# Re-ordered engine loops, a prologue split into steps and four places for expert weights in a recurrent-attention and expert kernel

### Which function is being tuned?

```python
xn = layernorm(x)                                    # x: (2, 512, 256)
q, k, v = (silu(conv4(xn @ W)) for W in (Wq, Wk, Wv))  # 16 heads of 128
g = -exp(A_log) * softplus(xn @ Wfa @ Wfb + dt_bias)
beta = sigmoid(xn @ Wb)
q, k = l2norm(q) * 128 ** -0.5, l2norm(k)
for t in range(512):                                 # one state S (128 x 128) a head
    S = S * exp(g[t])[:, None]
    u = (v[t] - k[t] @ S) * beta[t]
    S = S + outer(k[t], u)
    o[t] = q[t] @ S
s = (rmsnorm(o) * sigmoid(xn @ Wga @ Wgb)) @ Wo
W = top-8 softmax of xn @ gate_w.T over 64 experts   # routing weights
f = sum over experts of (silu(gate) * up * W) @ down + sigmoid(xn @ sg) * shared expert
out = x + s * silu(f)
```

### What was edited?

The steps of the prologue behind the first projection (gate, router, shared expert, beta, routing) become steps of the loops with a semaphore each. The expert units get a table that says in which round each part runs, four places for their weights instead of two, and a ring of three for their hidden values. Their routing weights are broadcast unit by unit (two transfers of 64 KB each) into four places. The bodies of the loops of all four compute engines are put into a new order. The diff is cut; the step functions that are not shown keep what they compute.

```diff
         xT = sb("xT", P, KT, SEQ)
         fa = sb("fa", P, SEQ)
         ga = sb("ga", P, TAIL)
-        wbc = sb("wbc", P, PAIRS, TAIL)
+        wbc = sb("wbc", P, UNIT_SLOTS, PPU, TAIL)
         f_shared = sb("f_shared", P, HID)
         wpc = sb("wpc", P, 2, WPC)
-        gu = sb("gu", P, 2, PPU, KT, 2, P)
-        dw = sb("dw", P, 2, PPU, HID)
+        gu = sb("gu", P, UNIT_SLOTS, PPU, KT, 2, P)
+        dw = sb("dw", P, UNIT_SLOTS, PPU, HID)
         wo = sb("wo", P, 2, HID)
...
+            def load_route(w):
+                after(sp, "expert_weigh", w - UNIT_SLOTS)
+                sp.wait_ge(d_route, 16)
+                by_half = route_dram.rearrange("(n e) t -> e n t", e=2)
+                for e in range(2):
+                    sp.dma_start(wbc[e * INNER:(e + 1) * INNER, w % UNIT_SLOTS, :, :],
+                                 by_half[e:e + 1][:, PPU * w:PPU * (w + 1)].to_broadcast([INNER, PPU, TAIL]))\
+                        .then_inc(d_wbc[w % UNIT_SLOTS], 16)
 
...
+                units(load_gate_up, i, {0: 3})
...
+                once(send_route, i, 1)
+                units(load_route, i, {1: 0})
...
             def project_z(u):
 
                 loaded(pe, d_wp, u)
-                after(pe, "copy_k", u - 2)
-                after(pe, "expert_hidden", u - 1)
+                if u == 0:
+                    pe.wait_ge(done["fa_copy"], 1)
+                elif u == 1:
+                    after_units(pe, 0)
+                else:
...
+            def turn_route():
+                pe.wait_ge(done["sh_hidden"], 1)
+                pe.wait_ge(done["routed"], 1)
                 pe.transpose(CHB[0:EXPERTS, P:P + TAIL], routed, ident)
-                mm(CHB[:, 2 * P:2 * P + HID], sh_hidden, wsd_sb, start=True, stop=True).then_inc(pro_p, 1)
...
             for i in range(HEADS + 6):
-                run(level, i - 4, 4)
+                once(gate_a, i, 0)
+                once(router, i, 0)
+                once(shared_gate_up, i, 0)
+                once(betas, i, 0)
+                once(clear_sums, i, 0)
+                run(turn_k, i - 5)
+                run(inv_w, i - 4, 1)
                 run(solve, i - 5, 0)
+                run(project_q, i - 3)
                 run(inv_t, i - 4, 1)
+                run(level, i - 4, 2)
+                run(grow, i - 5, 0)
                 run(out_project, i - 6)
                 run(project_z, i - 3)
-                run(grow, i - 5, 0)
+                run(old, i - 5, 1)
+                run(level, i - 4, 3)
                 run(inv_w, i - 4, 2)
+                run(solve, i - 5, 1)
+                run(inv_t, i - 4, 2)
+                run(level, i - 4, 4)
+                run(grow, i - 5, 1)
+                run(project_v, i - 2, 0)
+                run(old, i - 5, 2)
+                run(project_v, i - 2, 1)
                 run(level, i - 4, 5)
-                run(inv_t, i - 4, 2)
-                run(old, i - 5, 1)
-                run(project_v, i - 2, 0)
-                run(solve, i - 5, 1)
                 run(inv_w, i - 4, 3)
-                once(finish_prologue, i, 2)
+                run(solve, i - 5, 2)
+                units(expert_gate_up, i, {3: 0, 4: 1, 5: 2, 6: 3, 7: 4, 8: 5, 9: 6, 10: 7, 11: 8, 12: 9, 13: 10, 14: 11, 15: 12, 16: 13, 17: 14, 18: 15}, 0)
+                run(grow, i - 5, 2)
+                run(inv_t, i - 4, 3)
                 run(level, i - 4, 6)
-                run(inv_t, i - 4, 3)
-                run(grow, i - 5, 1)
-                run(project_v, i - 2, 1)
-                run(old, i - 5, 2)
-                run(expert_gate_up, i - 3, 1)
-                run(solve, i - 5, 2)
+                units(expert_gate_up, i, {3: 0, 4: 1, 5: 2, 6: 3, 7: 4, 8: 5, 9: 6, 10: 7, 11: 8, 12: 9, 13: 10, 14: 11, 15: 12, 16: 13, 17: 14, 18: 15}, 1)
+                run(old, i - 5, 3)
                 run(inv_w, i - 4, 4)
-                run(level, i - 3, 0)
                 run(norms, i - 3)
                 run(inv_t, i - 4, 4)
-                run(grow, i - 5, 2)
-                run(expert_down, i - 5)
-                run(expert_gate_up, i - 3, 0)
+                run(solve, i - 5, 3)
+                once(turn_route, i, 1)
+                units(expert_down, i, {4: 0, 5: 1, 6: 2, 7: 3, 8: 4, 9: 5, 10: 6, 11: 7, 12: 8, 13: 9, 14: 10, 15: 11, 16: 12, 17: 13, 18: 14, 19: 15})
+                run(read_out, i - 5)
+                run(inv_w, i - 4, 5)
                 run(project_k, i - 2, 0)
-                run(old, i - 5, 3)
-                run(inv_w, i - 4, 5)
+                run(inv_t, i - 4, 5)
+                run(inv_x, i - 4)
+                run(level, i - 3, 0)
+                run(project_k, i - 2, 1)
+                run(turn_v, i - 3)
+                run(inv_w, i - 4, 6)
                 run(level, i - 3, 1)
-                run(solve, i - 5, 3)
-                run(inv_x, i - 4)
-                run(inv_t, i - 4, 5)
-                run(read_out, i - 5)
-                run(project_k, i - 2, 1)
-                run(inv_w, i - 4, 6)
-                run(level, i - 3, 2)
-                run(turn_v, i - 3)
-                run(turn_k, i - 4)
-                once(clear_inverse, i, 2)
+                once(clear_inverse, i, 3)
                 run(inv_t, i - 4, 6)
-                run(level, i - 3, 3)
-                run(project_q, i - 2)
                 run(turn_o, i - 5)
-                run(inv_w, i - 3, 1)
...
-            for i in range(HEADS + 8):
-                run(gate_plus, i - 6)
-                run(silu_kq, i - 6)
-                run(copy_u, i - 8, 1)
-                run(copy_w, i - 7, 3)
-                run(exp_e, i - 6)
-                run(tap_v, i - 5)
-                run(square, i - 6)
-                run(copy_w, i - 7, 4)
-                run(copy_u, i - 8, 2)
-                run(quads, i - 7)
-                run(expert_silu, i - 6)
-                run(copy_w, i - 7, 5)
-                run(log_n, i - 6)
-                run(copy_u, i - 8, 3)
-                run(copy_x, i - 7)
-                run(half_n, i - 6)
-                run(out_square, i - 8)
-                run(gate_exp, i - 8)
-                run(out_log, i - 8)
-                once(finish_prologue_act, i, 1)
-                run(out_rms, i - 8)
-                run(silu_v, i - 6)
-                run(copy_w, i - 7, 6)
-                run(copy_v, i - 6)
-                run(tap_k, i - 5)
-                run(copy_k, i - 7)
-                run(copy_o, i - 8)
-                run(tap_q, i - 5)
-                run(copy_w, i - 6, 1)
-                run(copy_u, i - 7, 0)
-                run(plus_z, i - 5)
-                run(copy_w, i - 6, 2)
+            for i in range(HEADS + 7):
+                once(copy_fa, i, 0)
+                once(copy_ga, i, 0)
+                once(route_exp, i, 0)
+                run(copy_w, i - 6, 3)
+                run(copy_u, i - 7, 2)
+                run(silu_kq, i - 5)
+                run(square, i - 5)
+                units(expert_silu, i, {5: 0, 6: 1, 7: 2, 8: 3, 9: 4, 10: 5, 11: 6, 12: 7, 13: 8, 14: 9, 15: 10, 16: 11, 17: 12, 18: 13, 19: 14, 20: 15})
+                run(copy_w, i - 6, 4)
+                once(shared_silu, i, 1)
+                once(gates, i, 1)
+                once(copy_route, i, 2)
+                run(log_n, i - 5)
+                run(copy_u, i - 7, 3)
+                run(quads, i - 6)
+                run(half_n, i - 5)
+                run(copy_w, i - 6, 5)
+                run(out_square, i - 7)
+                run(out_log, i - 7)
+                run(out_rms, i - 7)
+                run(copy_x, i - 6)
+                run(tap_k, i - 4)
+                run(copy_w, i - 6, 6)
+                run(copy_v, i - 5)
+                run(copy_o, i - 7)
+                run(gate_exp, i - 5)
+                run(silu_v, i - 4)
+                run(copy_w, i - 5, 1)
+                run(copy_k, i - 6)
+                run(copy_u, i - 6, 0)
+                run(tap_q, i - 4)
+                run(plus_z, i - 4)
+                run(copy_w, i - 5, 2)
+                run(copy_u, i - 6, 1)
+                run(gate_plus, i - 4)
+                run(exp_e, i - 4)
+                run(tap_v, i - 3)
...
-            for i in range(HEADS + 13):
+            for i in range(HEADS + 14):
+                run(keys, i - 14, 7)
+                run(total, i - 13, 4)
+                run(keys, i - 13, 1)
+                run(keys, i - 13, 2)
+                run(total, i - 13, 5)
+                run(total, i - 13, 6)
+                run(total, i - 13, 7)
+                run(keys, i - 13, 3)
                 run(fresh, i - 12)
+                run(keys, i - 13, 4)
+                run(keys, i - 13, 5)
+                run(total, i - 12, 1)
+                run(total, i - 12, 2)
                 run(keys, i - 13, 6)
-                run(total, i - 12, 1)
-                run(keys, i - 13, 7)
-                run(total, i - 12, 2)
                 run(total, i - 12, 3)
```

(189 more changed lines are left out.)

181 lines of the change are left out of this document (73 added, 108 removed).

### What does the profiler show before the change?

One profiled execution on the slowest core, in us unless ns is written; L12 is line 12 of the kernel. 1 busy time (PEld: TensorE's weight loads), 2 busy tenths in 40 slices (PEclk: granted clock), 3 DMA queues, 4 the chain that ended last, 5 costly groups with the idle time before them and its releaser, 6 DMA issues.

```text
span 485.0 us, 23980 instructions; the slowest of 8 cores (471.1 to 485.0 us)
## 1 busy us (share of the span) xinstructions
PE 409.6 (84%) x9875; PEld 309.6 (64%) x9875; DVE 321.3 (66%) x1097; ACT 341.5 (70%) x709; POOL 157.3 (32%) x267
## 2 busy tenths in 40 slices
PE   0966999989898989898979898988989898879873
PEld 0634667767676767676757676776767676667652
DVE  3246565668687877787877787767878687744222
ACT  3466565788888787888878787858888788671412
POOL 2004243334343425243433434334343434323000
PEclk9998575899999999999999999989999899965556
DMA  7159110121212121212121212120312000010000
GB/s 212 54 96 254 49 46 3 49 65 49 68 48 79 48 79 46 78 50 79 48 78 48 79 46 81 46 61 24 86 42 92 33 19 22 5 45 14 3 1 11
DMA packets 15003, 28.34 MB, mean 58 GB/s; under 512 B 1200, under 2 KB 8624, under 8 KB 14896
## 3 DMA queue, kind: packets, MB, share of 16 engines
q1 hardware_dynamic: 14896, 26.81, 19.1%
HBM read 26.64 MB, written 0.16 MB: 55 GB/s over the span
## 4 chain that ended last, share of the span: by engine, by line
PE 68%; ACT 13%; issue 11%; DVE 6%; DMA 1%; POOL 0%; DVEq 0%; ACTq 0%
PE FB L380 6%; PE IA L494 5%; PE FB L576 5%; ACT L1056 5%; PE LV L438 5%; PE IA L470 5%; PE CHB L551 4%; PE CHB L541 3%; PE ACC L584 3%; PE CHB L530 3%; PE FB L366 3%; PE FB L372 3%; PE LV L424 2%; PE FB L389 2%; PE ACC L569 2%
## 5 line engine op out<-in xcount | busy, mean ns | idle before, releaser
L1322 POOL TENSOR_TENSOR kq<-kq,tot 128x256 f32<-128x256 f32 x96 | 84.5, 880 | 184.9 <-PE LV L438 156.7
L1056 ACT ACT_TABLE_LOAD x101 | 129.6, 1283 | 2.5 <-PEq L1438 0.7
L773 DVE TENSOR_TENSOR KpQ<-KpQ,tot 128x320 f32<-128x320 f32 x96 | 50.8, 530 | 39.6 <-PE LV L438 25.8
L438 PE MATMUL LV<-KpQ,kq 128*32 128x16 f32 (+1 forms) x2560 | 39.2, 193 | 7.6 <-DVE KpQ L725 2.7
L1307 POOL TENSOR_TENSOR tot<-E 128x320 f32<-128x320 f32 x16 | 12.8, 800 | 91.0 <-ACT E L1089 91.0
L1187 ACT ACTIVATE U<-CHB,scal 128x128 f32<-128x128 f32 x64 | 23.1, 360 | 24.9 <-PE CHB L541 24.9
L1164 ACT ACTIVATE Tf<-TP 32x160 f32<-32x160 f32 x64 | 21.4, 335 | 26.1 <-DVE TP L850 25.6
L438 PEld LDWEIGHTS LV<-KpQ,kq 128*32 128x32 f32 x2560 | 29.9, 117 | 14.5 <-DVE KpQ L725 4.6
L706 DVE SCALAR_TENSOR_TENSOR act_v<-FB,wpc,act_v 128x511 f32<-128x511 f32 (+2 forms) x48 | 35.6, 741 | 4.9 <-ACT act_v L1099 4.8
L576 PEld LDWEIGHTS FB<-xT,gu 128*128 128x128 f32 x256 | 35.9, 209 | 2.5 <-issue 1.5
L576 PE MATMUL FB<-xT,gu 128*128 128x128 f32 x256 | 37.5, 294 | 0.0
(11 more groups left out here) (175 smaller groups left out, 941.6 us busy)
## 6 DMA issues: line engine op xcount, KB each, us to landing
wpc<-wproj SPq DMA_DIRECT2D x16, 518.0 KB, 3.6
gu<-wgu SPq DMA_DIRECT2D x16, 512.0 KB, 4.2
dw<-wdown SPq DMA_DIRECT2D x16, 256.0 KB, 2.6
wbc<-route_rows SPq DMA_DIRECT2D x2, 1024.0 KB, 13.6
wo<-wout SPq DMA_DIRECT2D x16, 128.0 KB, 4.1
xw<-x SPq DMA_DIRECT2D x1, 512.0 KB, 5.4
pro<-wab SPq DMA_DIRECT2D x1, 256.0 KB, 5.9
mask<-masks SPq DMA_DIRECT2D x1, 224.0 KB, 7.7
```

The source lines that it names most:

```text
L438: m = mm(packed(bank[block_of(b), at:at + n * HT], n, s), k[:, c, b, :], seconds(q[:, c:c + n, b, :], s), start=True, stop=True)
L773: tt(q, q, by.to_broadcast([P, (EXT - lo) // (2 * s), s]), ALU.mult).then_inc(done[f"queries{l}"], 1)
L1056: ac.preload_act_table_set(name)
L1322: tt(k, k, by.to_broadcast([P, hi // (2 * s), s]), ALU.mult).then_inc(done[f"keys{l}"], 1)
```

### How fast was the old version?

| | before |
|---|---|
| time, median of 3 | 490.31 us |
| profiled execution: its own time / its span | 487.03 / 485.0 us |
| PE, DVE, ACT, POOL busy | 409.6 (84%), 321.3 (66%), 341.5 (70%), 157.3 (32%) us |
| chain that ended last | PE 68%, ACT 13%, issue 11%, DVE 6%, DMA 1% |

### What did the forecast say?

TensorE was taken to set the pace, idling mostly at ScalarE's table loads. One load less a head at 0.8 us gives 16 x 0.8 = 13 us, so 490.3 - 13 = 477 us, 8 times in 10 between 460 and 495.

### Faster or slower?

The kernel now needs 7.3% less time.

| | before | after |
|---|---|---|
| time, median | 490.25 us (4 runs, 488.94 to 494.93) | 454.79 us (4 runs, 453.28 to 459.05) |
| ratio, 95% interval | | 0.9275 [0.9187, 0.9363] |
| profiled execution: its own time / its span | 487.03 / 485.0 us | 454.21 / 452.4 us |
| PE busy | 409.6 us (84%) | 394.2 us (87%) |
| ScalarE: table loads, busy | 101, 341.5 us | 84, 322.1 us |

A forecast was written before the change was run, and what follows sets the result against it.

The forecast's parts named there:

- the table load: ScalarE: five function-table loads a head instead of six, 20.5 us less work there, counted as 0.8 us a head, 13 us.
- the two moves: ScalarE's loop: softplus of the gate behind softplus of z, expert SiLU behind SiLU of k and q; six loads become five.
- Little of the rest is on the path: Outside the vanished load: prologue about 1 us either way, broadcast the same bytes, four weight places nothing by themselves.
- the prologue: Steps before the heads: same work, a few a little earlier or later, about 1 us either way.
- the drain: End of the kernel, 450 to 485 us: a serial chain, left as it is in the forecast.
- The broadcast moves the same bytes: Expert routing weights: same bytes in smaller pieces, counted among the rest that is little on the path.
- The waits behind the loads: TensorE waits at ScalarE's loads before the copy of U and the SiLU of v, 2.5 us together; these loads stay.
- idle time of 2.6 us a head: TensorE in the steady part: idles about 2.6 us of each 25.3 us head, nearly all from ScalarE's table loads.
- TensorE's own work: Steady part, 210 to 300 us: TensorE busy 80.7 of 90 us at full clock, said to stay.
- The rival: TensorE waits behind GpSimd's products 0.8 us more a head, drain grows 2 us: 505 us; slower by over 2%: 0.16.

### Why was the prediction right about the table load and wrong about the rest?

The main cause of the 35.5 us is the new order of the engines' loops, with the prologue split into steps and the third buffer for the hidden values; no run separates these. With two places and the 2 MB broadcast put back, the kernel still took 460.8 us, 0.9445 of before [0.928, 0.961]; with four places and the unit-wise broadcast alone in the kernel before it took 484.7 us, 0.994 [0.984, 1.004].

**The table load: right that it vanishes and what it is worth, with some luck in the size.** The prediction said that the sixth function-table load of each head goes away and is worth 0.8 us a head, 13 us. With a second load of the same table put into the kernel after, and nothing else, it took 467.2 us, 12.4 us more, 0.78 us a head (15.7 us by the ratios to before, with an estimate of 9 to 22 us from their intervals). An undisturbed round grew from 23.8 to 24.7 us. But by the parts of the slowest cores only 5.2 us of the price lay in the twelve middle rounds; 6.5 us lay in the first three, where the core with the second load was granted 0.88 of its clock between 31 and 90 us instead of 0.97, and the prediction had no term for that. That the sum of such parts met its 13 us is in part luck.

Of the two moves that the prediction named for the vanished load, one changed nothing: the softplus of the gate stood behind the softplus of z without a load between them before, too. What saves the load is that the exp that makes E now comes directly behind the softplus, ahead of the SiLU of k and q, so that the expert SiLU finds its table active.

The Trainium skill, page "ScalarE: Activation LUTs", section "What ACT_TABLE_LOAD costs", states about 1283 ns for the load and about 2.66 us for a whole switch with its drain. The traces agree on the load (1283 ns in every row) and not on the switch. ScalarE's instructions around a load in the kernel before are (start, length, what):

```profile
251.87 0.20 ACT L1214 ACTIVATE scal<-scal 128x1 f32<-128x1 f32 x1
252.09 1.28 ACT L1056 ACT_TABLE_LOAD   x1
253.39 0.63 ACT L1120 ACTIVATE act_v<-act_v 128x512 f32<-128x512 f32 x1
```

Here 1.3 us passed from the end of one function to the start of the next, with a switch between them, and the measurement decides.

**"Little of the rest is on the path": this is the step that failed.** The prediction counted the prologue, the order beside the load, and the drain as 1 us or nothing, and they gave the other 20 to 23 us. With the second load in it, the kernel after had undisturbed rounds of 24.7 us, longer than the 24.4 us of before, and yet took 20 to 23 us less. The traces put it in three places that the sum left as they were. On the slowest core of that kernel against that of before: 8.7 us in the first three rounds, 5.3 us in the twelve after, 6.0 us in the drain.

- *The first rounds.* The prediction counted the prologue as 1 us either way, which held up to the first softplus (31.3 and 32.0 us), and looked no further. Before, TensorE was granted 0.68 to 0.88 of its clock between 31 and 90 us on the eight cores, after it 0.97 to 1.00. The slow slices stood in the page of before, and the prediction did not price them: the first three rounds took 78.9 us before and 63.7 us after on the slowest cores. That the clock is the larger part of this shows in the old order with four places and the unit-wise broadcast: on the three cores that were granted 0.97 there, these rounds took 64.0 to 67.2 us.
- *The broadcast moves the same bytes, hence gives nothing: right for the whole time as far as it can be told, wrong for the first rounds.* Alone in the old order, places and unit-wise broadcast raised the early clock to 0.86 to 0.97, but the whole time did not move measurably. The new order alone raised it to 0.91 to 0.97. The two overlap, so their worths must not be added.
- *The rounds between.* In the old order six of the twelve rounds on the slowest core took over 25 us instead of 24.4. Only two of the six (28.1 and 25.8 us) had a clock fall; the other four (25.1 to 25.6 us) ran at full clock, and each holds a pause of 0.5 to 1.0 us in which TensorE waited for nothing that the profile shows (six such pauses, 5.0 us in all, between 150 and 390 us; five of 3.2 us after). With the load put back into the new order the twelve rounds took 24.7 to 25.3 us.
- *The drain.* It was left as it is; it took 72.3 us before, 64.7 us after, 66.3 us with the load put back, and 62.2 to 66.1 us with the order alone on its eight cores (68.0 to 72.7 before). The order did it. Which line of the order, no run isolates.

**The waits behind the loads.** The prediction said that the loads before the copy of U and before the SiLU of v stay on the path. Before, TensorE waited 1.3 us a head for the SiLU of v and 0.8 us for the copy of U; after, it waits 0.8 us for a copy of Ws behind a load and the SiLU of v, and for neither of the two themselves. But the idle time of 2.6 us a head was not all to be had: an undisturbed round shrank by 0.6 us. The prediction held TensorE's own work fixed, and that missed as well: in such a round its idle time fell from 2.2 to 1.1 us, and its busy time for the same 616 matmuls rose from 22.2 to 22.7 us. Why it rose stays open.

**The rival (levels 2 to 6 wait for GpSimd, 505 us)** did not come: no such wait is among the steady waits of after. It is a live danger all the same. With the exp that makes E put behind the SiLU of k and q in the kernel after, TensorE waited 5.3 us a head at level 6 for GpSimd, and the time was 568.7 us.

**A table load less is no gain by itself.** In the kernel before, the same saving was made by moving the exp ahead of the SiLU of k and q: 85 loads instead of 101, and 519.5 us. A copy that TensorE needs then stood behind two loads in a row, for 1.9 us a head. The prediction's price holds for a load that vanishes from an order that has room for it.

Not settled: which moves of the order keep the clock up, remove the pauses and shorten the drain. No run exchanged the list of one engine alone. And that the early clock follows from TensorE's pauses is argued, not shown. What the trace of before shows is one pause in the middle of a level, with nothing waited for (chain of waits, core 7):

```profile
43.49 0.30 PE LV L438 x11
43.79 2.27 issue
46.06 0.41 PE LV L438 x20
```

Five of the eight cores of before had such a pause of 1.9 to 2.3 us about there, the others of 1.4 to 1.6 us. The clock of core 7 stood at its lower level from 48 to 65 us; it did so again from 72 to 89 us, and ahead of that no such pause stands. Between 26 and 43 us the broadcast held the queues of core 7 before, and no instruction packet is in its record (queue, kind: packets, MB, share of 16 engines):

```profile
q1 hardware_dynamic: 4209, 2.43, 84.3%
```

The first one starts at 43.7 us, where the pause starts. After, on core 5, one came in the same stretch, and TensorE's longest pause without a wait between 24 and 75 us is 0.5 us:

```profile
q1 hardware_dynamic: 1442, 1.58, 35.5%
q8 instruction: 1, 0.02, 0.3%
```

The Trainium skill, page "Runtime: NRT & Kernel Launch", section "Instruction fetch mechanics", says that each engine's instruction memory is refilled in blocks of 16 KiB through a DMA queue of its own; the packets of q8 are of 16,384 bytes here, which agrees. A run that empties the queues around this one fetch was not made, and two runs speak against a simple link. With the 2 MB broadcast put back into the kernel after, it held the queues of core 5 for 88.9% of the same stretch, but one packet of q8 came within it, and no core had such a pause of 0.5 us or more before 59 us. With four places and the unit-wise broadcast in the old order, two cores had a pause of 1.2 and 1.4 us and kept a clock of 0.97. So the broadcast alone does not make the pause, and a pause of that length does not always bring the clock down.

### What carries over to other kernels?

In a kernel of strictly ordered engine queues, price a saved instruction by putting a copy of it back into the faster kernel: that leaves the order alone, while moving one line can cost more (519.5 instead of about 490 us, 568.7 instead of 455 us here) than the load is worth (12.4 us). And read the clock line of the page as part of the sum: the second round before took 28.8 us, 22 us of it at half clock, and after 22.4 us, while the steady round became only 0.6 us shorter. So fill, drain and slow slices need terms of their own in a forecast. Where the time is that of the slowest of eight cores, look at all of them: here they lay 13.9 us apart before and 4.0 us after.

### What did the runs show of the hardware?

- What a clock fall within a round costs goes by how long it lasts: before, a round with a mean granted clock of 0.93 and no pause took 25.8 us instead of 24.4; with the transpose of v moved, a round at 0.84 took 28.5 us and the one ahead of it, at 1.00, 24.9 us.
- A TensorE pause without any wait, at full clock, made rounds of 24.4 us up to 1.2 us longer (25.6 us, with a pause of 1.0 us, on core 7 before).
- A second load of the table that is already active is not skipped: 16 of them stand in the trace with 1283 ns each, and they cost 12.4 us.
- GpSimd's and VectorE's products changed lengths with the order, at unchanged shapes: GpSimd's key product went from 880 to 693 ns on average, VectorE's query product from 530 to 622 ns. With the order alone they were 693 and 611 ns, with the places alone 876 and 529 ns. Why is not shown. Both rows, before and after:

```profile
L1322 POOL TENSOR_TENSOR kq<-kq,tot 128x256 f32<-128x256 f32 x96 | 84.5, 880 | 184.9 <-PE LV L438 156.7
...
L773 DVE TENSOR_TENSOR KpQ<-KpQ,tot 128x320 f32<-128x320 f32 x96 | 50.8, 530 | 39.6 <-PE LV L438 25.8
```

```profile
L1414 POOL TENSOR_TENSOR kq<-kq,tot 128x256 f32<-128x256 f32 x96 | 66.5, 693 | 104.7 <-PE LV L480 100.2
L836 DVE TENSOR_TENSOR KpQ<-KpQ,tot 128x320 f32<-128x320 f32 x96 | 59.7, 622 | 3.2 <-PE LV L480 1.7
```
